# Adding the token inside the expert rows, and scratch buffers laid out per partition

**Trace summary.** One profiled execution on the slowest core, in us unless ns is written; L12 is line 12 of the kernel. 1 busy time (PEld: TensorE's weight loads), 2 busy tenths in 40 slices (PEclk: granted clock), 3 DMA queues, 4 the chain that ended last, 5 costly groups with the idle time before them and its releaser, 6 DMA issues. The chain is left out here.

```text
span 1745.6 us, 26249 instructions
## 1 busy us (share of the span) xinstructions
PE 1190.8 (68%) x6392; PEld 937.7 (54%) x6393; DVE 1254.3 (72%) x3165; ACT 688.8 (39%) x1748; POOL 647.8 (37%) x599
## 2 busy tenths in 40 slices
PE   4689899889898300066542799999999999990000
PEld 4578788778787300055442467676767666660000
DVE  4788888888876399787763567676767676754897
ACT  3266476466555200022211334343434444443343
POOL 4253153252341000037777133333333333342653
PEclk9799999999998755576655799999999999995555
DMA  2304214124132246167645121212121212117762
GB/s 82 97 1 133 90 42 132 62 70 132 43 114 85 60 149 237 55 197 238 218 166 166 54 65 54 65 54 66 55 66 54 65 52 68 51 34 232 247 225 72
DMA packets 170146, 180.99 MB, mean 104 GB/s; under 512 B 11756, under 2 KB 158960, under 8 KB 169584
## 3 DMA queue, kind: packets, MB, share of 16 engines
q1 hardware_dynamic: 157424, 146.72, 27.1%
q0 software_dynamic: 12672, 33.71, 5.5%
HBM read 116.15 MB, written 65.28 MB: 104 GB/s over the span
## 5 line engine op out<-in xcount | busy, mean ns | idle before, releaser
L1502 PE MATMUL bank<-arena 128*128 x544 | 241.0, 596 | 0.1
L1521 PE MATMUL bank<-arena 128*128 x1088 | 240.6, 379 | 0.5 <-ACT arena L1549 0.5
L1592 DVE TENSOR_TENSOR arena<-bank,arena 128x512 f32<-128x512 f32 x136 | 93.8, 691 | 177.2 <-PE bank L1502 177.2
L1521 PEld LDWEIGHTS bank<-arena 128*128 128x128 f32 x1088 | 204.2, 190 | 27.1 <-issue 0.7
L1457 POOL DMA_INDIRECT pair_out_scratch<-arena x136 | 137.2, 1009 | 198.7 <-ACT arena L1556 164.5
L1502 PEld LDWEIGHTS bank<-arena 128*128 128x128 f32 x544 | 103.9, 191 | 117.3 <-issue 115.7
L1183 POOL DMA_INDIRECT slots_scratch<-arena x128 | 126.5, 989 | 50.6 <-issue 40.4
L1543 ACT ACTIVATE arena<-bank 128x256 f32<-128x256 f32 x136 | 45.3, 384 | 246.1 <-PE bank L1492 245.9
L477 PE MATMUL bank<-arena 128*128 128x256 f32 x512 | 117.7, 386 | 9.9 <-DVE arena L377 9.9
L1566 ACT ACTIVATE arena<-arena 128x512 f32<-128x512 f32 x136 | 85.8, 631 | 92.0 <-DVE arena L1608 88.8
L1247 ACT ACTIVATE arena<-bank 128x512 f32<-128x512 f32 x32 | 18.2, 600 | 246.3 <-PE bank L1214 245.8
(11 more groups left out here) (257 smaller groups left out, 2800.0 us busy)
## 6 DMA issues: line engine op xcount, KB each, us to landing
arena<-slots_scratch SPq DMA_DIRECT2D x136, 129.0 KB, 2.2
arena<-x_dram SPq DMA_DIRECT2D x34, 512.0 KB, 4.6
arena<-ctx_rows_dram SPq DMA_DIRECT2D x32, 512.0 KB, 7.0
x_scratch<-arena SPq DMA_DIRECT2D x16, 1024.0 KB, 7.3
arena<-x_scratch SPq DMA_DIRECT2D x32, 512.0 KB, 6.4
arena<-pair_out_scratch SPq DMA_DIRECT2D x32, 512.0 KB, 7.7
arena<-ctx_cols_dram SPq DMA_DIRECT2D x16, 512.0 KB, 9.1
arena<-w_dram SPq DMA_DIRECT2D x16, 512.0 KB, 10.5
```

Source lines behind the costliest of these rows:

```text
L1502: ins = pe.matmul(ps[u][:, :], xs_t[:, u, c, :], pick(w1_sb, e[u])[:, :, c, :].rearrange("p e n -> p (e n)"), start=(c == 0), stop=(c == K ...
L1521: ins = pe.matmul(ps[4 + u][:, 0:D], h_t[:, u, c, :], pick(w2_sb, e[u])[:, :, c, :].rearrange("p e n -> p (e n)"), start=(c == 0), stop=(c ...
L1592: dve.tensor_tensor(hu(u), ps[u][:, :].unsqueeze(1), pick(b1_sb, e[u]), ALU.add)\
```

**Old kernel.**

- median of 3 runs: 1750.07 us (1749.54 to 1752.13)
- the profiled execution: 1747.39 us, its span 1745.6 us
- busy over the span: PE 1190.8, DVE 1254.3, ACT 688.8, POOL 647.8 us
- expert stage, 1000 to 1550 us: PE 530.71, DVE 382.01, POOL 202.37 of 550 us; granted clock 1.00
- last stage, 1620 us to the end: PE 0, DVE 104.73, ACT 47.95, POOL 62.42 of 126 us
- one turn of VectorE in the last stage: L1736 2.28, L1740 2.29, L1743 2.71 (8 of them), L1747 0.62 (8), L1750 2.27, L1754 2.29, L1757 4.45 us
- one group of ScalarE in the last stage: L1713 4.04 us (8 of them), L1705 4.02 us (8)

**Computes.**

```python
def _L0_ffn_ref(x, ...):                    # x is the layer-normed residual
    xf = x.reshape(-1, shape[-1])
    gates = jax.nn.softmax(xf @ gate_w, axis=-1)
    topw, topi = jax.lax.top_k(gates, K)                      # K = 2
    topw = topw / jnp.sum(topw, axis=-1, keepdims=True)
    combine = jnp.sum(topw[:, :, None] * jax.nn.one_hot(topi, E, dtype=xf.dtype), axis=1)
    h = jnp.einsum('td,edh->teh', xf, w1) + b1
    h = _ln(h, ln1_g, ln1_b)
    h = jax.nn.gelu(h, approximate=False)
    y = jnp.einsum('teh,ehd->ted', h, w2) + b2
    out = jnp.einsum('ted,te->td', y, combine)
    out = _ln(out + xf, ln_g, ln_b)
    return out.reshape(shape)

x = x + _L0_attn_ref(_layernorm(x), ...)
x = x + _L0_xattn_ref(ctx_1024, _layernorm(x))
x = x + _L0_ffn_ref(_layernorm(x), ...)
```

**Modification.** The expert row becomes (h w2 + b2 + token) times the gate weight; VectorE makes b2 + token in a new instruction per tile, right behind the bias of the up matmul, and adds it where b2 was added. The last stage no longer makes the token again and adds only two rows. The shift of its normalisation moves from VectorE to GpSimd, as a product and a change of sign, ahead of the next group's turn. The gate stage no longer keeps the scale and shift of each token. x1, x2 and the expert rows lie in DRAM as group, partition, sequence, column, so that each half-group load takes 4 KB in one run per partition instead of four runs of 1 KB; the output keeps its layout.

```diff
-    x1_dram = nc.dram_tensor("x1_scratch", [B, P, D], F32)
+    x1_dram = nc.dram_tensor("x1_scratch", [NG, P, G, D], F32)
     dist_dram = nc.dram_tensor("dist_scratch", [B, P, P], F32)
-    x2_dram = nc.dram_tensor("x2_scratch", [B, P, D], F32)
+    x2_dram = nc.dram_tensor("x2_scratch", [NG, P, G, D], F32)
     slots = nc.dram_tensor("slots_scratch", [EXPERTS * REGION + P, ROW], F32)
...
                                   {"p": P} if "(" in pattern else {}))).then_inc(done, 16)
+
+
+        def load_packed(eng, tile, dram, g, done):
+
+            for half in range(2):
+                part = slice(half * G // 2, (half + 1) * G // 2)
+                eng.dma_start(tile[:, part].unsqueeze(1),
+                              dram[bass.ds(g, 1), :, part].rearrange("n p g d -> p n g d")).then_inc(done, 16)
...
         eps_c = sem("eps_c")
-        xf_copied, kept_moments = sem("xf_copied"), sem("kept_moments")
+        xf_copied = sem("xf_copied")
         xft_psum, xft_ready = sem("xft_psum"), sem("xft_ready")
...
                     sp.wait_ge(x2_ready, g * PAIR + (PAIR + FREE))
-                    sp.dma_start(x2_dram[bass.ds(g * G, G)].rearrange("g p d -> p g d"), x2[parity])\
+                    sp.dma_start(x2_dram[bass.ds(g, 1)].rearrange("n p g d -> p n g d"), x2[parity].unsqueeze(1))\
                       .then_inc(x2_stored, 16)
...
                         apart(sp)
-                        load_group(sp, x2[parity], x1_dram, g + 2, x1_in[parity])
+                        load_packed(sp, x2[parity], x1_dram, g + 2, x1_in[parity])
                     if ahead > 0:
...
                 load_group(sp, ctx, ctx_rows, 0, ctx_in)
-                load_group(sp, x2[0], x1_dram, 0, x1_in[0])
-                load_group(sp, x2[1], x1_dram, 1, x1_in[1])
+                load_packed(sp, x2[0], x1_dram, 0, x1_in[0])
+                load_packed(sp, x2[1], x1_dram, 1, x1_in[1])
                 sp.wait_ge(warp_psum, PAIR + FREE)
...
                 for k in range(2):
-                    pool.iota(pair_row[:, k, :], pattern=[[P, G]], base=k * T, channel_multiplier=1,
+                    pool.iota(pair_row[:, k, :], pattern=[[1, G]], base=k * T, channel_multiplier=G,
                               allow_small_or_imprecise_dtypes=True).then_inc(tables_made, 1)
...
                               rstd_c, xf_ready)
-
-                    dve.tensor_copy(xf_scale[:, 0, bass.ds(g * G, G)], rstd[:, :])
-                    dve.scalar_tensor_tensor(xf_scale[:, 1, bass.ds(g * G, G)], moments[:, :, 0], -1.0,
-                                             rstd[:, :], ALU.mult, ALU.mult).then_inc(kept_moments, 1)
                     if ahead > 0:
...
             sem("ht_psum"), sem("ht_ready"), sem("y_psum"), sem("y_biased"), sem("y_ready"))
-        meta_ready = sem("meta_ready")
+        meta_ready, xb_ready = sem("meta_ready"), sem("xb_ready")
...
                             sp.wait_ge(meta_ready, m * 2 - 2)
+                            apart(sp)
+                            sp.wait_ge(xb_ready, m * U - (2 * U - 1 - u))
                             apart(sp)
...
             def _(dve):
-                def outputs(m, j, e, before):
+                def outputs(m, j, before):
+                    dve.wait_ge(xb_ready, m * U + U)
                     for u in range(U):
...
                             dve.wait_ge(y_out[j][u], before * 16)
-                        dve.tensor_tensor(y[j][:, u, :].unsqueeze(1), ps[4 + u][:, 0:D].unsqueeze(1),
-                                          pick(b2_sb, e[u]), ALU.add).then_inc(y_biased, 1)
+                        dve.tensor_tensor(y[j][:, u, :], ps[4 + u][:, 0:D], xb[j][:, u, :], ALU.add)\
+                           .then_inc(y_biased, 1)
...
                            .then_inc(h_ready, 1)
+                        dve.wait_ge(xs_in[j][u], before * 16 + 16)
+                        if not (isinstance(m, int) and m < 2):
+                            dve.wait_ge(y_biased, m * U - (2 * U - 1 - u))
+                        dve.tensor_tensor(xb[j][:, u, :].unsqueeze(1), xs[j][:, u, 0:D].unsqueeze(1),
+                                          pick(b2_sb, e[u]), ALU.add).then_inc(xb_ready, 1)
                     for u in range(U):
...
                     if not (isinstance(m, int) and m < 1):
-                        e = table(dve, mybir.EngineType.DVE, tile_expert, m - 1)
-                        outputs(m - 1, 1 - j, e, before - 1 + j)
+                        outputs(m - 1, 1 - j, before - 1 + j)
                 units(dve, unit)
-                e = table(dve, mybir.EngineType.DVE, tile_expert, NU - 1)
-                outputs(NU - 1, (NU - 1) % 2, e, (NU - 1) // 2)
+                outputs(NU - 1, (NU - 1) % 2, (NU - 1) // 2)
...
-        ya, yb, res, res_b, xfc, mix, z = ([carve(G, D) for _ in range(2)] for _ in range(7))
+        ya, yb, res, res_b, mix, z = ([carve(G, D) for _ in range(2)] for _ in range(6))
         norms = [(carve(G, 6), carve(G, 2), carve(G)) for _ in range(2)]
-        shift = [carve(G) for _ in range(2)]
+        product, shift = ([carve(G) for _ in range(2)] for _ in range(2))
         g_sb = carve(D)
...
         out_stored = [sem(f"out_stored{j}", FREE) for j in range(2)]
-        xf_again, mixed = sem("xf_again"), sem("mixed")
         mix_done = sem("mix_done", FREE)
         stats_d, moments_d, rstd_d = sem("stats_d"), sem("moments_d"), sem("rstd_d")
-        eps_d, shift_done, z_normed, z_scaled = (
-            sem("eps_d"), sem("shift_done"), sem("z_normed", FREE), sem("z_scaled"))
+        eps_d, product_done, shift_done, z_normed, z_scaled = (
+            sem("eps_d"), sem("product_done"), sem("shift_done"), sem("z_normed", FREE), sem("z_scaled"))
         res_ready, out_ready = sem("res_ready"), sem("out_ready", FREE)
-        y_rows = pair_out.rearrange("(k s p) d -> k s p d", k=2, p=P)
+        y_rows = pair_out.rearrange("(k n p g) d -> k n p g d", k=2, p=P, g=G)
...
                 def load(g, j):
-                    load_group(sp, res[j], x2_dram, g, res_in[j])
-                    load_group(sp, ya[j], y_rows[0], g, ya_in[j])
-                    load_group(sp, yb[j], y_rows[1], g, yb_in[j])
+                    load_packed(sp, res[j], x2_dram, g, res_in[j])
+                    load_packed(sp, ya[j], y_rows[0], g, ya_in[j])
+                    load_packed(sp, yb[j], y_rows[1], g, yb_in[j])
...
                         inverse_deviation(pool, f, moments_d, eps_d, rstd_d, norms[j])
+                        pool.wait_ge(rstd_d, f + 1)
+                        pool.tensor_tensor(product[j], norms[j][1][:, :, 0], norms[j][2], ALU.mult)\
+                            .then_inc(product_done, 1)
+                        pool.wait_ge(product_done, f + 1)
+                        apart(pool)
+                        pool.tensor_scalar(shift[j], product[j], -1.0, None, ALU.mult).then_inc(shift_done, 1)
                 turns(pool, turn)
...
             def _(act):
-                def inputs(g, j, u):
-
-                    act.wait_ge(res_in[j], u * 32 + 32)
-                    act.wait_ge(mix_done, g + (FREE - 1))
-                    apart(act)
-                    for b in range(G):
-                        act.activation(xfc[j][:, b, :], res[j][:, b, :], ACT.Identity,
-                                       bias=xf_scale[:, 1, bass.ds(g * G + b, 1)],
-                                       scale=xf_scale[:, 0, bass.ds(g * G + b, 1)]).then_inc(xf_again, 1)
-
                 def normed(g, j, u):
...
-
-                inputs(0, 0, 0)
-                with act.Fori(0, NG // 2 - 1) as n:
-                    inputs(n * 2 + 1, 1, n)
-                    normed(n * 2, 0, n)
-                    inputs(n * 2 + 2, 0, n + 1)
-                    normed(n * 2 + 1, 1, n)
-                inputs(NG - 1, 1, NG // 2 - 1)
-                normed(NG - 2, 0, NG // 2 - 1)
-                normed(NG - 1, 1, NG // 2 - 1)
+                with act.Fori(0, NG // 2) as n:
+                    for j in range(2):
+                        normed(n * 2 + j, j, n)
...
                     if f is not None:
-                        stats, moments, rstd = norms[j]
+                        stats, moments, _ = norms[j]
                         dve.wait_ge(ya_in[j], u * 32 + 32)
                         dve.wait_ge(yb_in[j], u * 32 + 32)
-                        dve.tensor_tensor(ya[j], ya[j], yb[j], ALU.add).then_inc(mixed, 1)
-                        dve.wait_ge(mixed, f + 1)
-                        dve.wait_ge(xf_again, f * G + G)
                         dve.wait_ge(z_normed, f * G + (FREE - G))
-                        dve.tensor_tensor(mix[j], ya[j], xfc[j], ALU.add).then_inc(mix_done, 1)
+                        dve.tensor_tensor(mix[j], ya[j], yb[j], ALU.add).then_inc(mix_done, 1)
                         dve.wait_ge(mix_done, f + (1 + FREE))
...
                         dve.tensor_tensor(z[1 - j], z[1 - j], res_b[1 - j], ALU.add).then_inc(out_ready, 1)
```

(9 more changed lines are left out.)

**Forecast.** VectorE was taken to set the last stage's pace, its two-input work alternating with GpSimd's. Six steady turns save 30 us, the first 6, the tail 2: 38 us, less 1 for the expert stage, giving 1713 us, range 1703 to 1728.

**Effect.** The edit saved 2.7% of the run time.

| | before | after |
|---|---|---|
| median | 1749.8 us (1749.03 to 1752.13, 4 runs) | 1703.38 us (1699.5 to 1704.55, 4 runs) |
| span of the profiled execution | 1745.6 us | 1701.8 us |
| start of VectorE's first sum in the last stage | 1592.37 us | 1596.22 us |
| from there to the start of its last sum | 125.5 us | 78.0 us |
| from there to the end | 27.7 us | 27.6 us |

The ratio is 0.973, with a 95% interval of 0.9717 to 0.9743: 46 us faster. The last three rows come from the traces and say where the time went: 47.5 us were saved in the last stage, all of it between the first and the last sum, and 3.9 us were lost ahead of it.

A forecast was written before the change was run, and what follows sets the result against it.

The forecast's parts named there:

- this queueing: Last stage: the tiny shift takes 4.45 us, starting 0.06 us after GpSimd's 4.49 us residual add and ending with it.
- the shift with its wait: Last stage, VectorE: moving the shift takes 4.45 us plus 1.56 us of waiting for GpSimd's power off each turn.
- the second add: Last stage, VectorE: the change takes this add, 2.29 us, off each turn.
- ScalarE's later start: Last stage: ScalarE's 4.0 us normalisation starts only after GpSimd's product and sign change, returning part of the gain.
- GpSimd's power: Last stage: GpSimd's 1.5 us of power can still hold VectorE up, returning part of the gain.
- this give-back: Last stage: part of each turn's gain returns through ScalarE, GpSimd's power and residual add; turn placed at 13.5 us.
- The first turn: Last stage: the first turn, no longer 14.5 us but until its data are in, saves 6 us.
- The tail: End of the last stage: saves 2 us.
- The token's add: Expert stage: a 128x256 VectorE add, about 0.3 us per tile, 136 times, falls into up-matmul waits; charged 1 us.
- The forecast's own rival: Expert stage: the add delays statistics and down matmuls, 136 x 0.37 = 50 us against 38, 1762 us; chance of slower 0.03.
- 38 less 1: Whole kernel: 38 us saved in the last stage, less 1 us charged for the expert stage's add.
- the transfers to be no limit: Last stage: 4.2 MB per group at 350 to 370 GB/s are 11.6 us, no lower limit above the 13.5 us turn.

**Why the prediction was right about the cause and too small on the gain.**

**The cause.** The kernel is 46 us faster (1749.8 to 1703.38 us; forecast 1713, with 1703 to 1728 as the range, so at its fast edge), mainly because the shift of the last normalisation no longer stands on VectorE behind GpSimd's residual add. With the shift moved alone, the kernel took 1718.31 us in place of 1750.22; with everything else of the change but the shift left on VectorE, it took 1732.54. So the move of the shift is worth 29 to 32 of the 46 us, the token in the expert rows and the layout together 14 to 18. The shift is 0.17 us of work and took 4.45 us per turn, because GpSimd's 4.49 us add had started 0.06 us before it. With no work removed, but the residual add held back until the sum was made, the shift took 0.17 us and the kernel 1729.8 us. The prediction named this queueing and took the shift with its wait, 6.0 us, and the second add, 2.3 us, off each turn; that was right: the shift moved alone shortened the turn from 18.5 to 13.8 us, everything else without it to 16.0 us. The Trainium skill, page "SBUF — State Buffer", section "Who interferes with whom", states that a VectorE instruction with two inputs in SBUF, the on-chip memory where the tiles lie, contends with a GpSimd instruction that reads SBUF, and one with at most one such input does not, outside VectorE's 2-port modes. These traces agree: the two-input shift is held for 4.45 us, and the one-input statistics keep 2.71 us beside a 4.53 us residual add.

**The turn, the step that was mis-sized.** The forecast gave back 3.3 of those 8.3 us, as one figure for three causes: ScalarE's later start, GpSimd's power, and its residual add. It placed a turn at 13.5 us; it measured 11.7 on the mean. Over six steady turns that is 6 x 1.8 = 11 us of gain too little. The step that failed is this give-back: 1.5 us in place of 3.3, above all because GpSimd's 1.5 us of power does not hold VectorE's next sum up. That sum started at 1627.27 us, while the power ran until 1628.88 us, and took its plain 2.29 us. With the power replaced by a multiplication, the kernel took 1701.99 us in place of 1703.38 and its steady turns 11.71 us in place of 11.72. The turn is now VectorE's own 10.2 us plus 1.3 us of waiting for ScalarE, whose 4.04 us begin 0.5 us behind the sum, plus 0.2 us for the end of the residual add, which reaches into the scale. That explains 1.5 of the 1.8 us; where the forecast meant the other 0.3 us to arise, it does not say.

**The ends of the stage.** The first turn was forecast to lose 6 us and lost 6.8 (14.5 to 7.7 us). The tail, from the last sum to the end, was forecast to lose 2 us and lost 0.2: the second add, 2.3 us, is gone, but the scale of the group before, which stood ready until now, waits 1.4 us for ScalarE inside it and takes 0.2 us longer beside the residual add, and product and sign change take 0.5 us more than the shift alone did.

**The expert stage.** The token's add was put at 0.3 us per tile and measured 0.415 us, 56 us in all; the step that it falls into VectorE's waits, for about 1 us, was right. (The forecast's own rival, in which it is not hidden, priced it at 0.37.) From the first transpose to the last scatter the stage took 601.5 us before and 602.4 after. VectorE's waits for the up matmuls fell from 177.2 to 148.3 us, and those for the down matmuls from 33.5 to 12.9 us.

**Ahead of the last stage.** No change was forecast in the gate stage, whose scatters went from 187.8 to 191.4 us. The change is not needed for that: two kernels have the code of before in that stage, and their scatters took 191.5 us (only the shift moved) and 188.8 us (only the residual add delayed). Single scatters issued while VectorE makes its two-input masks grow from 0.96 us to between 1.5 and 2.6: four in the kernel after, three and two in those two kernels, and none in the profiled execution of before, beside the stage's second scatter, which takes 1.96 or 1.97 us in every one. With one trace of each kernel it is not shown whether the change makes this more frequent.

**The sum.** In the traces: 6 x 6.78 + 6.78 + 0.17 = 47.6 us off the last stage, 3.85 back ahead of it, 43.8 us between the two profiled executions (the medians are 46.4 us apart). The forecast had 38 less 1. Its misses partly cancel: 11 us too little for the turns and 0.8 for the first, against 1.8 too much for the tail and 2.9 ahead of the stage. That is luck: with the turn put at 11.7 us and nothing else changed, the same reckoning gives about 1702 us, outside the range.

The forecast took the transfers to be no limit; they were none, but only just. It put them at 11.6 us per group (4.2 MB at 350 to 370 GB/s are 11.4 to 12.0 us), and the turn is now 11.7. From the third sum on VectorE waited for no load, but between 1610 and 1670 us the DMA engines were busy 96% of the time at 340 GB/s (65% and 215 GB/s before). A further cut of VectorE's work would by this estimate bring little here, which no run tried. With the runs of 1 KB put back the kernel took 1707.16 us, its steady turns again 11.7 us; the 3.8 us between the medians are not clear of the spread of the runs.

**What to carry to other kernels.**

A tiny instruction with a duration of microseconds is probably waiting: look for the other engine's instruction that ends when it does, and move or delay one of the two, before cutting work. In this kernel, delaying one GpSimd add until VectorE was in its one-input statistics brought 20 us for one line. Where an instruction of the other engine overlaps yours, read from a trace whether it holds you up before charging its length: the 1.5 us that GpSimd's power computed here cost VectorE nothing. And compare means over several turns before reading a few tenths of a microsecond: here turns of 11.6 and 11.85 us alternate.

**What was not expected of the hardware.**

GpSimd's power on 128x8 takes 1.69 us with nothing beside it and 3.67 us when it is issued at the start of a VectorE add of 2.29 us. It is held like GpSimd's one-input addition on 128x8 just ahead of it, which takes 0.25 us alone and 2.16 beside VectorE's scale. But a VectorE sum with two inputs that starts as that add ends, while the power has 1.6 us to go, takes 2.29 us, no more. The Trainium skill, page "SBUF — State Buffer", section "🔬 SBUF: two separate sides", calls the pair of SBUF ports that VectorE and GpSimd share an exclusive lock that the first to start holds for the whole instruction. That is what the 4.5 us residual add does to VectorE (4.45 us for a shift of 0.17, 6.08 us for a sum of 2.29), and for the small power it is not so in this trace, where the measurement decides. That it lets go once its operands are read is the likeliest reading, not one that a run isolates.
